# Expert routing: weight bounds as root sums of squares on ScalarE, scales behind the scan, one-hot rows shared out anew

## The edit

In the first layer, the two maximum reductions of the weights on VectorE give way to two squares with sums and one square root on ScalarE, so the scales come from root sums of squares of each partition and not from its largest magnitude. VectorE's scale work moves from before the scan to behind it, with its two steps on TensorE. The load of ScalarE's table for Exp moves behind the squares. Small constants are loaded once and kept in one place for both expert layers, and the second loads only its 16 parts of weights. The ring of one-hot rows has 16 places instead of 8. ScalarE makes 12 of the 64 low one-hot rows in the first layer and 24 in the second, where it made 32 in each; GpSimd makes none of the high ones in the first layer and 21 in the second, where it made 21 in each; VectorE makes the others: 116 instead of 75 in the first layer, 83 instead of 75 in the second. The order of GpSimd's own work is unchanged: all subtractions, then its one-hots.

```diff
@@ -183,8 +183,13 @@
         self.o_rows = nc.dram_tensor("o_rows", (NB * BLK, D), F32)
         self.gathered = [core.sem(f"gathered{i}") for i in range(RING)]
         self.fetched = [core.sem(f"fetched{i}") for i in range(GRING)]
-        self.kept = (nc.dram_tensor("kept_w1", (P, E, 2, H), F16), nc.dram_tensor("kept_w2", (P, E, 2, Experts.HC, D), F16),
-                     nc.dram_tensor("kept_b1T", (P, E * Experts.HC), F32), nc.dram_tensor("kept_scales", (P, 8), F32))
+        E, HC = Experts.E, Experts.HC
+        self.small = [core.ctx.enter_context(nc.sbuf_tensor(f"experts_{name}", shape, dt)) for name, shape, dt in (
+            ("b1T", [P, E * HC], F32), ("b2", [P, E, D], F32), ("wg", [P, E], F32), ("bg", [P, E], F32), ("order", [P, E], F32),
+            ("tri", [P, 2, P], F16), ("iota", [P, P], F16), ("iota_e", [P, 2, WORDS * 8], F32), ("token", [P, TILES], F32),
+            ("scales", [P, 8], F32))]
+        self.small_loaded = core.sem("small_loaded")
+        self.kept = (nc.dram_tensor("kept_w1", (P, E, 2, H), F16), nc.dram_tensor("kept_w2", (P, E, 2, HC, D), F16))
 
 
 class Experts:
@@ -206,22 +211,14 @@
         self.W1, self.b1, self.W2, self.b2 = a["L0_ffn_W1"], a["L0_ffn_b1"], a["L0_ffn_W2"], a["L0_ffn_b2"]
         self.w1 = sb("w1", [P, self.E, 2, self.H], F16)
         self.w2 = sb("w2", [P, self.E, 2, self.HC, D], F16)
-        self.b1T = sb("b1T", [P, self.E * self.HC])
-        self.b2_all = sb("b2", [P, self.E, D])
-        self.wg = sb("wg", [P, self.E])
-        self.bg_all = sb("bg", [P, self.E])
-        self.order = sb("order", [P, self.E])
-        self.tri = sb("tri", [P, 2, P], F16)
-        self.iota = sb("iota", [P, P], F16)
-        self.iota_e = sb("iota_e", [P, 2, WORDS * 8])
-        self.token = sb("token", [P, TILES])
-        self.scales = sb("scales", [P, 8])
-        self.small_loaded = core.sem(f"small_loaded{self.layer}")
+        self.small = shared.small
+        self.b1T, self.b2_all, self.wg, self.bg_all, self.order, self.tri, self.iota, self.iota_e, self.token, self.scales = self.small
+        self.small_loaded = shared.small_loaded
         self.saved = core.sem(f"experts_saved{self.layer}")
         self.y_rows, self.o_rows, self.gathered, self.kept = shared.y_rows, shared.o_rows, shared.gathered, shared.kept
 
     SMALL = 16 * 8
-    KEPT = 18
+    KEPT = 16
 
     def load_small(self, sp):
         for dst, src in ((self.wg[:], self.Wg), (self.bg_all[:], self.bg.unsqueeze(0).broadcast_to([P, self.E])),
@@ -233,10 +230,8 @@
 
     def part(self, n):
 
-        w1, w2, b1T, scales = (x.ap() for x in self.kept)
-        if n < 2:
-            return (b1T, self.b1T[:]) if n == 0 else (scales, self.scales[:])
-        e = (n - 2) // 2
+        w1, w2 = (x.ap() for x in self.kept)
+        e = n // 2
         return (w1[:, e], self.w1[:, e]) if n % 2 == 0 else (w2[:, e], self.w2[:, e])
 
     def keep(self, sp, n):
...
@@ -373,15 +369,17 @@
         pe.wait_ge(self.diag_ready, 1)
         t.matmul(self.ps[:, 384:387], self.ones[0:3, :], self.diag[0:3, :], start=True, stop=True).then_inc(self.spread, 1)
 
-    def dve_most1(self, dve):
-        dve.wait_ge(self.w1_loaded, 16)
-        self.nc.vector.tensor_reduce(self.most[:, 0:1], self.raw1[:].rearrange("p e h -> p (e h)"), AX_X, ALU.max,
-                                     apply_absolute_value=True).then_inc(self.most_ready, 1)
-
-    def dve_most2(self, dve):
-        dve.wait_ge(self.w2_loaded, 16 * self.w.E)
-        self.nc.vector.tensor_reduce(self.most[:, 1:2], self.raw2[:].rearrange("p e c d -> p (e c d)"), AX_X, ALU.max,
-                                     apply_absolute_value=True).then_inc(self.most_ready, 1)
+    def act_bounds(self, act):
+
+        s, w = self.nc.scalar, self.w
+        act.wait_ge(self.w1_loaded, 16)
+        s.activation(w.w1[:].rearrange("p e n h -> p (e n h)")[:, 0:w.E * w.H], self.raw1[:].rearrange("p e h -> p (e h)"),
+                     ACT.Square, accum_out=self.most[:, 0:1]).then_inc(self.squared, 1)
+        act.wait_ge(self.w2_loaded, 16 * w.E)
+        s.activation(w.w2[:].rearrange("p e n c d -> p (e n c d)")[:, 0:w.E * w.H], self.raw2[:].rearrange("p e c d -> p (e c d)"),
+                     ACT.Square, accum_out=self.most[:, 1:2]).then_inc(self.squared, 1)
+        act.wait_ge(self.squared, 2)
+        s.activation(self.most[:, 0:2], self.most[:, 0:2], ACT.Sqrt).then_inc(self.most_ready, 2)
 
     def dve_peaks(self, dve, link):
         v, w = self.nc.vector, self.w
...
@@ -424,9 +422,9 @@
     HB = HC // PER_BANK
     TE = TILES * E
     FRONT = 16 * E
-    HOT = 8
-    by_act = [n for n in range(2 * TILES) if n % 2]
-    by_pool = [n for n in range(2 * TILES) if n % 3 == 2]
+    HOT = 16
+    by_act = [n for n in range(2 * TILES) if n % 8 in (1, 4, 6) and (layer or n > 30)]
+    by_pool = [n for n in range(2 * TILES) if n % 3 == 2] if layer else []
     by_dve = [[n for n in range(2 * TILES) if n not in other] for other in (by_act, by_pool)]
     with ExitStack() as ctx:
         def sb(name, shape, dt=F32):
@@ -516,7 +514,6 @@
                     if prep:
                         prep.load(sp)
                     else:
-                        w.load_small(sp)
                         w.load(sp)
                     if after:
                         after.load(sp)
@@ -569,10 +566,6 @@
                             normalize(g + 2)
                         low_rows(g)
                         take_logits(g)
-                        if prep and g == 2:
-                            prep.dve_most1(dve)
-                        if prep and g == 5:
-                            prep.dve_most2(dve)
                     dve.wait_ge(logits_ready, GROUPS)
 
                     shape = [P, TILES, E]
@@ -589,8 +582,6 @@
                     link(v.scalar_tensor_tensor(flat(logits[:]), flat(mine[:, 0]), -1e30, flat(logits[:]), ALU.mult, ALU.add))
                     pick(1)
                     v.tensor_tensor(gap[:, 0], best[:, 1], best[:, 0], ALU.subtract).then_inc(gap_ready, 1)
-                    if prep:
-                        prep.dve_peaks(dve, link)
                     dve.wait_ge(front_ready, 2)
                     link(v.tensor_tensor(flat(both[:]), flat(mine[:, 0]), flat(mine[:, 1]), ALU.add))
@@ -602,6 +593,8 @@
                     run = runs[:, 0, FRONT:]
                     v.tensor_copy(last16[:], runs[:, 1, FRONT + TE - E:]).then_inc(last_ready, 1)
                     link(v.tensor_tensor(run, runs[:, 1, FRONT:], flat(both[:]), ALU.subtract))
+                    if prep:
+                        prep.dve_peaks(dve, link)
                     dve.wait_ge(counted, 1)
 
                     link(v.tensor_scalar(count[:], ps_c[:, E:2 * E], 1.0 / BLK, 0.5 - 0.5 / BLK, ALU.mult, ALU.add))
@@ -676,11 +669,11 @@
                         if g + 1 < GROUPS:
                             turn(g + 1)
                         score(g)
-                    if prep:
-                        prep.pe_peaks(pe)
                     pe.wait_ge(last_ready, 1)
                     t.matmul(ps_c[:, 0:E], w.tri[:, 0], last16[:], start=True, stop=True)
                     t.matmul(ps_c[:, E:2 * E], w.tri[:, 1], last16[:], start=True, stop=True).then_inc(counted, 1)
+                    if prep:
+                        prep.pe_peaks(pe)
                     for n in range(2 * TILES):
                         if n in by_act:
                             pe.wait_ge(low_hot_act, by_act.index(n) + 1)
@@ -698,9 +691,10 @@
                     core.ln_sqrt(act, var_ready, rstd_ready)
                     if prep:
                         act.wait_ge(core.half_ready, 1)
-                    s.activation(core.warm[:], core.minus_half[:, 0:1], ACT.Exp).then_inc(core.passed, 1)
                     if prep:
                         prep.act_bias(act)
+                    else:
+                        s.activation(core.warm[:], core.minus_half[:, 0:1], ACT.Exp).then_inc(core.passed, 1)
                     for g in range(GROUPS):
                         act.wait_ge(y_ready, g + 1)
                         s.mul(y16[:, g * GROUP:(g + 1) * GROUP, 0, :], y[:, g % YR], w.Y_SCALE).then_inc(high_ready, 1)
@@ -708,10 +702,13 @@
                         if g >= 2:
                             act.wait_ge(scored, g - 1)
                         s.copy(yT[:, g % 2, :], ps_y[:, g % 2, :]).then_inc(yT_ready, 1)
+                    if prep:
+                        prep.act_bounds(act)
+                        s.activation(core.warm[:], core.minus_half[:, 0:1], ACT.Exp).then_inc(core.passed, 1)
                     act.wait_ge(gap_ready, 1)
                     s.activation(gap[:, 1], gap[:, 0], ACT.Exp).then_inc(exp_ready, 1)
                     if prep:
-                        prep.act_scale(act)
+                        prep.act_highs(act)
 
                     act.wait_ge(digits_ready, 1)
                     for m in range(len(by_act) + 1):
```

(5 more changed lines are left out.)

## What the kernel has to compute

```python
gates = jax.nn.softmax(x @ Wg + bg, axis=-1)            # 8 experts
_, top_idx = jax.lax.top_k(gates, 2)
mask = jax.nn.one_hot(top_idx, E, dtype=gates.dtype).sum(axis=-2)
g = gates * mask
g = g / jnp.maximum(jnp.sum(jnp.abs(g), axis=-1, keepdims=True), 1e-12)
h = jax.nn.gelu(jnp.einsum('btd,edh->bteh', x, W1) + b1[None, None], approximate=False)
eo = jnp.einsum('bteh,ehd->bted', h, W2) + b2[None, None]
x = x + 0.5 * jnp.einsum('bte,bted->btd', g, eo)
```

## The kernel as it stood

| the routings in the profile | first layer, us | second layer, us |
|---|---|---|
| first and last addition to logits (VectorE) | 19.72 and 41.07 | 732.29 and 748.72 |
| last logits to the counts' first instruction (start to start) | 13.93 | 9.00 |
| scales ready, ScalarE starts to scale | 48.86 | none |
| first and last start of a GpSimd subtraction (1.15 to 1.40 us each) | 50.85 and 68.78 | none |
| ScalarE's one-hot work, 32 rows | 71.14 to 91.23 | 764.40 to about 784 |

### Profiler output for the unedited kernel

One profiled execution on the slowest core, in us unless ns is written; L12 is line 12 of the kernel. 1 busy time (PEld: TensorE's weight loads), 2 busy tenths in 40 slices (PEclk: granted clock), 3 DMA queues, 4 the chain that ended last, 5 costly groups with the idle time before them and its releaser, 6 DMA issues. The chain is left out here.

```text
span 1481.4 us, 32973 instructions
## 1 busy us (share of the span) xinstructions
PE 1144.0 (77%) x11344; PEld 732.7 (49%) x11344; DVE 1138.1 (77%) x2551; ACT 816.1 (55%) x1538; POOL 660.5 (45%) x857
## 2 busy tenths in 40 slices
PE   4159993598988879888546996348988898998894
PEld 4139981355545445554435996344443444443333
DVE  7959983788887897899585997567868877877643
ACT  3578872645335325411246885017877676778881
POOL 0566634564674674356026664542432431421100
PEclk9999995698889989999557998557999999999996
DMA  9005451000000000000421333000000000000000
GB/s 274 15 25 169 127 75 32 22 9 1 22 10 2 17 14 2 2 2 1 141 73 52 90 93 57 24 14 5 12 23 1 16 22 8 15 9 8 2 15 8
DMA packets 57444, 55.84 MB, mean 38 GB/s; under 512 B 11354, under 2 KB 46084, under 8 KB 57284
## 3 DMA queue, kind: packets, MB, share of 16 engines
q1 hardware_dynamic: 48196, 35.10, 7.7%
q0 software_dynamic: 9088, 18.63, 5.7%
HBM read 32.97 MB, written 20.73 MB: 36 GB/s over the span
## 5 line engine op out<-in xcount | busy, mean ns | idle before, releaser
L2120 ACT ACTIVATE l_probs<-l_ps 128x1024 f32<-128x1024 f32 (+1 forms) x320 | 288.0, 946 | 106.1 <-PE l_ps L2006 104.1
L764 POOL DMA_INDIRECT ffn_yg<-y_rows,ffn_index x156 | 156.1, 1000 | 75.7 <-PE ffn_ps_t L779 38.9
L2025 PE MATMUL l_ps<-l_probs,l_vs 128*32 128x512 f32 (+3 forms) x1536 | 165.1, 519 | 29.2 <-DVE l_oTs L2353 16.4
L847 ACT ACTIVATE ffn_hT<-ffn_ps_h,experts_b1T,experts_scales 128x256 f32<-128x256 f32 x312 | 151.1, 563 | 25.9 <-PE ffn_ps_h L794 24.9
L267 POOL DMA_INDIRECT combine_og<-o_rows,combine_place x128 | 140.0, 1094 | 53.7 <-issue 31.7
L1290 PE MATMUL ssm_ps<-ssm_X,ssm_near 32*32 32x256 f32 x2048 | 137.2, 419 | 1.6 <-DVE ssm_Y L1733 1.6
L2344 DVE TENSOR_TENSOR l_probs<-l_probs,last_tri 128x256 f32<-128x256 f32 x256 | 102.0, 437 | 39.2 <-ACT l_probs L2120 37.7
L2006 PE MATMUL l_ps<-l_qkT 32*128 32x512 f16 (+3 forms) x768 | 110.1, 338 | 17.7 <-ACT l_probs L2120 15.6
L872 DVE SCALAR_TENSOR_TENSOR ffn_h<-ffn_hT,experts_scales,ffn_h 128x512 f16<-128x512 f32 x156 | 117.2, 752 | 5.5
L810 PE MATMUL ffn_ps_o<-experts_w,ffn_h 128*128 x624 | 112.0, 219 | 2.0 <-DVE ffn_h L872 2.0
L1532 POOL TENSOR_TENSOR ssm_u_out<-ssm_ysum,ssm_zx 128x256 f32<-128x256 f32 x32 | 69.0, 2157 | 98.6 <-DVE ssm_ysum L1744 98.5
(11 more groups left out here) (344 smaller groups left out, 2932.0 us busy)
## 6 DMA issues: line engine op xcount, KB each, us to landing
o_rows<-ffn_out_sb SPq DMA_DIRECT2D x78, 128.0 KB
y_rows<-ffn_y SPq DMA_DIRECT2D x8, 512.0 KB, 3.7
kept_w<-experts_w SPq DMA_DIRECT2D x16, 256.0 KB
experts_w<-kept_w SPq DMA_DIRECT2D x16, 256.0 KB, 5.8
ffn_yg<-y_rows,ffn_index POOLq DMA_INDIRECT x156
x_res<-in_L_attn_x SPq DMA_DIRECT2D x4, 512.0 KB, 6.1
prep_raw<-in_L_ffn_W SPq DMA_DIRECT2D x1, 2048.0 KB, 10.7
prep_raw<-in_L_ffn_W SPq DMA_DIRECT2D x8, 256.0 KB, 6.5
```

The costliest lines, as they stand in the source:

```text
L764: g_.indirect_dma_start(yg[:, i % RING, j].rearrange("p n d -> p (n d)"), None, w.y_rows.ap(), bass.IndirectOffsetOnAxis(ap=index[:, n:n + ...
L847: s.activation(hT[:, i % 2, c, :], ps_h[:, i % 2, c, :], ACT.Gelu, bias=w.b1T[:, bass.ds(e * HC + c, 1)], scale=SC[:, 6:7]).then_inc(h_rea ...
L2025: ins = t_.matmul(ps_o[VP * h:VP * h + VP, q0 % H:q0 % H + width], vs[:, s % 2, kb, h, :], probs[:, n % PSLOTS, i, at:at + width], start=( ...
L2120: s_.activation(probs[:, w % PSLOTS, i:i + n, 0:width], ps_s[w % 2][:, i:i + n, 0:width], ACT.Exp, scale=SCALE / (UNIT * UNIT)).then_inc(S ...
```

## Measured

New time over old: 0.9943, so faster.

The kernel after the change took 1478.02 us (median of six runs, 1474.02 to 1479.71), the kernel before in the same comparison 1486.22 us (six runs, 1483.11 to 1488.17). The ratio is 0.9943, with a 95% interval of 0.9927 to 0.9959, so 0.57% faster; the medians are 8.2 us apart.

A forecast was written before the change was run, and what follows sets the result against it. One VectorE chain (logits, top two, scan, slots, one-hot rows) was taken to set the order in both routings. Gains of 0.6 + 3.1 + 2.9 = 6.6 us off 1486.5 gave 1480 us, 1475 to 1484 in 8 of 10 cases.

The forecast's parts named there:

- Second layer, loads: Second layer's routing: the 7.2 us until the small loads land shrink to the 4 us normalization needs, a 3.1 us gain.
- Second layer, one-hots: Second layer's one-hot rows, with the new shares: 17.4 us by VectorE instead of 20.3, a 2.9 us gain.
- First layer, logits: First layer's front: two maximum reductions leave VectorE, TensorE's group pace remains, so 5 us of the 8.8 are gained.
- First layer, counts and digits: First layer's scan and slots: counts start near 48 instead of 55.0 us, digits come near 63.5 instead of 71.0.
- First layer, one-hots: First layer's one-hot rows: VectorE's 116 take 24.4 us at about 0.21 each, only six or so done before 69 us.
- this layer's sum: First layer's routing as a whole: its end lies between 88 and 92.5 us against 91.4, likeliest gain 0.6 us.

## Review

### Why the prediction was right

The forecast was 1480 us (1475 to 1484), faster by over 0.2%; the time is 1478.02, faster by 0.57%. Main cause of the gain, 8.2 us by the medians: in the second expert layer the routing no longer waits for small loads, 3.1 us, and its one-hot rows no longer go at ScalarE's pace, 3.5 us; the first layer gave only 1.9 us. With the small constants loaded once and nothing else changed, the second layer's index and its first gather came 3.1 us earlier; with the new shares of the second layer alone its one-hots were 3.8 us shorter. The three sum to 8.5, and 8.13 us are left at the second layer's index, as 0.4 went between the layers.

- Second layer, loads: said 3.1 us, measured 3.08. TensorE's first matmul waited for the last small load until 7.12 us behind the norm's start; now it waits for the normalized rows, 4.07 us.
- Second layer, one-hots: said 2.9 us, from 20.3 to 17.4; measured 3.54 us, from 20.54 to 17.00. ScalarE, with 32 rows, was busy for 19.11 us of them before, and now VectorE is for 16.4 of 16.8 us with the new shares alone. The step was right, the size of a row on VectorE somewhat too large.
- First layer, logits: said 5 us of the 8.8 us of the two removed reductions; measured 4.90, as TensorE's pace of 2.45 us a group then sets the logits. The squares on ScalarE ended at 41.04 us, 3.6 us before the scan. No run takes this part of the change back alone; what it gave is read from the two timelines.
- First layer, counts and digits: said 48 and 63.5 us, measured 47.71 and 62.63. The scan, now ahead of the subtractions, took 2.27 us instead of 4.06, the 1.8 us that were said, and the cast behind it 0.17 instead of 1.00. While GpSimd runs a two-input subtraction (1.15 to 1.34 us), most of VectorE's instructions on SBUF data end only with it: one of 8 columns took 1.00 us where it takes 0.17 with the subtractions left out. The change did not remove this wait but moved it. The subtractions now start at 49.82 instead of 50.85 us, beside more of the slot work and the first one-hots, and cost 13.0 us there, by the kernel without them. Before, they cost some 12 us, an estimate: 9.5 in the slots (16.02 us against the 6.56 of the second layer) and 2.6 in the scan and the cast.
- First layer, one-hots: said that about six rows get done before the subtractions end; five did, from 62.63 to 68.18. With the subtractions left out the one-hots took 22.45 us, with them 27.08, and before the change 20.59. So of the 6.5 us by which 8.39 us of lead shrank to 1.90, 4.6 us are the subtractions, and the other 1.9 us go with the share of 116 rows that VectorE has instead of 75. With 96 rows on VectorE the index came 3.3 us earlier still.
- The mis-sized term is this layer's sum, 0.6 us against 1.90. It took 0.21 us for a row of VectorE and an end of the subtractions at 69 to 71 us; measured were 21.1 us busy for 112 instructions, 0.19 us each, and an end at 68.20. The 0.21 came from 17.90 us for 81 instructions, which is 0.22, in a stretch where some rows started 0.3 to 0.4 us apart. The subtractions ended early because only three of the 16 took 1.33 us or more, where seven had before; the others took 1.15 or 1.16. And the index before came at 91.61 us, not 91.4.

So the total was 1.6 us above the 6.6 us forecast: the first layer and the second layer's rows gave 1.3 and 0.6 us more than said, and 0.4 us went between the layers, which no term had.

The Trainium skill, "GPSIMD Engine Reference", section Specifications, says that GpSimd shares its SBUF interfaces with VectorE, in contention with VectorE's instructions in a two-port mode or with two SBUF inputs. The traces agree for the subtractions as far as they show it: instructions with two SBUF inputs were held (1.00 us instead of 0.17), and a reduction (0.69 us for 512 columns, with and without) and an instruction with one of its inputs in PSUM (0.16 us at 53.26 us, amid a subtraction) were not. TENSOR_SCALAR instructions on SBUF data were held too (1.08 us instead of 0.20 for 64 columns); no trace tells in which mode they ran.

### What to carry to other kernels

When a chain on VectorE runs beside two-input work on GpSimd, count one VectorE instruction of the kinds that are held for each GpSimd instruction until that work ends, as the one-hot rows did here, 1.1 us apart: to make the chain earlier moves the wait to the next instructions and may win little. Ask then when the other work ends and how much of the chain is left behind it; here 20 fewer rows on VectorE won 3.3 us more by the trace. And look in a repeated stage for constants that are loaded again: the last of eight small loads held the second routing for 3 us.

### What the runs showed of the hardware

- GpSimd's one-input TENSOR_SCALAR on fp16 rows, 0.63 to 0.76 us each, does not hold VectorE as the two-input subtraction does: in the second layer, 21 of them run beside VectorE's rows, which take 0.24 to 0.33 us there (one 0.39) and 0.24 to 0.31 us without them, where a subtraction makes a row 1.2 us. Rows back to back, without waits between them, do not slip past a subtraction either: five rows beside five subtractions.
- The same code, from the second index to the end, took 696.6, 700.6 and 696.7 us in the traces of before, of after and of the kernel with 32 rows on ScalarE, and 699.9, 700.5 and 703.7 us in the other three. The mean granted clock of the last window was 0.93, 0.91 and 0.90, and 0.92, 0.91 and 0.90 (1 is 2.4 GHz). Five of the six go in its order, but 696.7 us at 0.90 does not, and over the whole stretch it was 0.88 in all six. What sets the length is open. A profile pair can so hide half of an 8 us gain.
